# Two attention layers on eight cores: the vector engine's work of a tile in another order, and Q's softmax divided after attend

## The edit

Q's exponentials are written to QZ by ACT and are transposed undivided. C4 gets a seventeenth column of ones for each token, so that attend also gives the sum of Q's exponentials. The output of attend then takes 17 columns for 16 and two PSUM banks for one; some other PSUM tiles move for it. DVE transposes all 17, takes the reciprocal of the last, and POOL multiplies. In DVE's order, `gn_end` and the attention input of a new image come first in an iteration, K^T comes ahead of the fold of the statistics, and the input for tile t+3 comes last.

```diff
--- before.py
+++ after.py
@@ -113,28 +113,32 @@
 
         XQ = [sb("XQ0", [P, CH, N])[:], TS[:]]
 
-        RA, RB, E = ([[sb(f"{n}{w}{i}", [P, U, C]) for i in range(2)] for w in (Q, KEY)] for n in ("RA", "RB", "E"))
-        peak, total, rtotal = (sb(n, [P, 2, 2, U, HEADS]) for n in ("peak", "total", "rtotal"))
+        RA, RB = ([[sb(f"{n}{w}{i}", [P, U, C]) for i in range(2)] for w in (Q, KEY)] for n in ("RA", "RB"))
+        E = [sb(f"E{i}", [P, U, C]) for i in range(2)]
+        peak = sb("peak", [P, 2, 2, U, HEADS])
+        total, rtotal = (sb(n, [P, 2, U, HEADS]) for n in ("total", "rtotal"))
+        o_rtotal = sb("o_rtotal", [P, 2, U * HEADS])
         KZ = [sb(f"KZ{i}", [P, D, U + 1, HEADS]) for i in range(2)]
         QZ = [sb(f"QZ{i}", [P, HEADS, U + 1, D]) for i in range(2)]
         KT = [sb(f"KT{i}", [P, TH, U * D, TL]) for i in range(2)]
         QT = [sb(f"QT{i}", [P, TH, U * HEADS, TL]) for i in range(2)]
         VT = [sb(f"VT{i}", [P, TH, D, TL]) for i in range(2)]
+        o_sums = [sb(f"o_sums{i}", [P, D + 1, U * HEADS]) for i in range(2)]
         o_sb = [sb(f"o_sb{i}", [P, D, U, HEADS]) for i in range(2)]
         lin_sb = [sb(f"lin_sb{i}", [P, CH, C]) for i in range(2)]
         last_x = sb("last_x", [P, CH, C])
         V4 = sb("V4", [P, TB, TH, D, TL])
-        C4 = sb("C4", [P, TB, TH, D, TL])
+        C4 = sb("C4", [P, TB, TH, D + 1, TL])
 
         pairs = [ctx.enter_context(nc.psum_tensor(f"pair{i}", [P, U * BANK], F32)) for i in range(4)]
         banks = [pair[:, c * BANK:(c + 1) * BANK] for pair in pairs for c in range(2)]
         CV = [pairs[b * CH:(b + 1) * CH] for b in range(B)]
         L1 = [banks[b * 4:(b + 1) * 4] for b in range(B)]
-        QB, CT, OT, W = banks[2:6]
-        SPARE = banks[7]
-
-        kv_pair = [pairs[3 if t.t == 2 else 0] for t in TILES]
-        q_bank = [W if t.t == 2 else QB for t in TILES]
+        QB, CT, SPARE, W = banks[2:6]
+        OT = pairs[3]
+
+        kv_pair = [pairs[2 if t.t == 2 else 0] for t in TILES]
+        q_bank = [banks[6] if t.t == 2 else QB for t in TILES]
         KV = [pair[:].rearrange("p (u w n) -> p u w n", u=U, w=2) for pair in kv_pair]
 
         xr_loaded = [[sem(f"xr_loaded{b}{q}") for q in range(PIECES)] for b in range(B)]
@@ -159,9 +163,8 @@
         peak_done = (sem("peakq_done"), sem("peakk_done"))
         sub_done = (sem("subq_done"), sem("subk_done"))
         exp_done = (sem("expq_done"), sem("expk_done"))
-        sum_done = (sem("sumq_done"), sem("sumk_done"))
-        rsum_done = (sem("rsumq_done"), sem("rsumk_done"))
-        div_done = (sem("divq_done"), sem("divk_done"))
+        sum_done, rsum_done, div_done = sem("sum_done"), sem("rsum_done"), sem("div_done")
+        o_turned, o_rsum = sem("o_turned"), sem("o_rsum")
         kt_done, qt_done = sem("kt_done"), sem("qt_done")
         ctx_sum, ctx_done, o_sum, o_done = sem("ctx_sum"), sem("ctx_done"), sem("o_sum"), sem("o_done")
         lin_done, w_done, out_done, last_out = sem("lin_done"), sem("w_done"), sem("out_done"), sem("last_out")
@@ -307,13 +310,16 @@
 
             def attend(t):
                 if t.t:
-                    pe.wait_ge(o_done, t.t)
+                    pe.wait_ge(o_turned, t.t)
+                else:
+                    pe.wait_ge(rot_done[Q], 3)
                 pe.wait_ge(qt_done, t.t + 1)
                 pe.wait_ge(ctx_done, t.t + 1)
                 for s in range(S):
                     for tb in range(TB):
                         tok = tb * S + s
-                        out = OT[tb * SQ:(tb + 1) * SQ, s * TB * D:(s + 1) * TB * D].rearrange("p (b e) -> p b e", b=TB)
+                        at = s // (S // 2) * BANK + s % (S // 2) * TB * (D + 1)
+                        out = OT[tb * SQ:(tb + 1) * SQ, at:at + TB * (D + 1)].rearrange("p (b e) -> p b e", b=TB)
                         last = pe.matmul(out, QT[t.t % 2][:, tok // TL, :, tok % TL], C4[:, :, tok // TL, :, tok % TL],
                                          start=True, stop=True, tile_position=(0, tb * SQ))
                 last.then_inc(o_sum, 1)
@@ -322,7 +328,8 @@
                 if t.t:
                     pe.wait_ge(w_done, t.t)
                 else:
-                    pe.wait_ge(rot_done[Q], 3)
+                    pe.wait_ge(rot_done[KEY], 3)
+                    pe.wait_ge(vt_done, 3)
                 pe.wait_ge(o_done, t.t + 1)
                 for m in range(CH):
                     for u in range(U):
@@ -346,7 +353,7 @@
                     linear(p)
                 context(t)
                 if t.t == 0:
-                    keep_clock(2, OT)
+                    keep_clock(2, banks[7])
                 if t.t == LAST:
                     keep_clock(2)
                 elif p:
@@ -384,6 +391,11 @@
                     normalize(EV["conv0", b], b, XN[b][:, m, :], X[:, b, m, :], m).then_inc(xn1_done, 1)
 
 
+            act.wait_ge(zeros_done, ZEROS)
+            act.wait_ge(ones_done, 1)
+            for g in range(TB):
+                rows = slice(g * SQ, (g + 1) * SQ)
+                act.activation(C4[rows, g, :, D, :], ones[rows, 0:SQ].rearrange("p (a b) -> p a b", b=TL), ACT.Copy)
             for b in range(B):
                 normalize_pieces(b)
             pointwise_input(0)
@@ -404,7 +416,13 @@
 
             def exp(t, w):
                 act.wait_ge(sub_done[w], t.t + 1)
-                act.activation(E[w][t.t % 2][:], RA[w][t.t % 2][:], ACT.Exp).then_inc(exp_done[w], 1)
+                if w == Q:
+                    if t.t >= 2:
+                        act.wait_ge(qt_done, t.t - 1)
+                    out = QZ[t.t % 2][:, :, 0:U + 1:2, :].rearrange("p m u n -> p u m n")
+                    act.activation(out, RA[w][t.t % 2][:].rearrange("p u (m n) -> p u m n", n=D), ACT.Exp).then_inc(exp_done[w], 1)
+                else:
+                    act.activation(E[t.t % 2][:], RA[w][t.t % 2][:], ACT.Exp).then_inc(exp_done[w], 1)
 
             def spread_v(t, squares):
 
@@ -424,7 +442,7 @@
                 act.wait_ge(ctx_sum, t.t + 1)
                 for cg in range(TB):
                     rows = slice(cg * SQ, (cg + 1) * SQ)
-                    last = act.activation(C4[rows, cg].rearrange("p a e b -> p a b e"),
+                    last = act.activation(C4[rows, cg, :, 0:D].rearrange("p a e b -> p a b e"),
                                           CT[rows, :].rearrange("p (s b e) -> p b s e", s=S, b=TB),
                                           ACT.Copy, scale=SCALE)
                 last.then_inc(ctx_done, 1)
@@ -627,11 +645,11 @@
                 dve.wait_ge(add_done[w], t.t + 1)
                 dve.tensor_reduce(peak[:, t.t % 2, w], softmax_axis(RA[w][t.t % 2], w), AX.X, ALU.max).then_inc(peak_done[w], 1)
 
-            def sums(t, w):
-                dve.wait_ge(exp_done[w], t.t + 1)
-                dve.tensor_reduce(total[:, t.t % 2, w], softmax_axis(E[w][t.t % 2], w), AX.X, ALU.add).then_inc(sum_done[w], 1)
-                dve.wait_ge(sum_done[w], t.t + 1)
-                dve.reciprocal(rtotal[:, t.t % 2, w], total[:, t.t % 2, w]).then_inc(rsum_done[w], 1)
+            def sums(t):
+                dve.wait_ge(exp_done[KEY], t.t + 1)
+                dve.tensor_reduce(total[:, t.t % 2], softmax_axis(E[t.t % 2], KEY), AX.X, ALU.add).then_inc(sum_done, 1)
+                dve.wait_ge(sum_done, t.t + 1)
+                dve.reciprocal(rtotal[:, t.t % 2], total[:, t.t % 2]).then_inc(rsum_done, 1)
 
             def transpose_v(t):
                 if t.t >= 2:
@@ -642,7 +660,7 @@
             def transpose_k(t):
                 if t.t >= 2:
                     dve.wait_ge(ctx_sum, t.t - 1)
-                dve.wait_ge(div_done[KEY], t.t + 1)
+                dve.wait_ge(div_done, t.t + 1)
                 for u in range(U):
                     last = dve.transpose(KT[t.t % 2][:, :, u * D:(u + 1) * D, :].rearrange("p a d b -> p d a b"),
                                          KZ[t.t % 2][:, :, u:u + 2, :])
@@ -651,7 +669,7 @@
             def transpose_q(t):
                 if t.t >= 2:
                     dve.wait_ge(o_sum, t.t - 1)
-                dve.wait_ge(div_done[Q], t.t + 1)
+                dve.wait_ge(exp_done[Q], t.t + 1)
                 for u in range(U):
                     last = dve.transpose(QT[t.t % 2][:, :, u * HEADS:(u + 1) * HEADS, :].rearrange("p a h b -> p h a b"),
                                          QZ[t.t % 2][:, :, u:u + 2, :])
@@ -659,10 +677,14 @@
 
             def transpose_o(t):
                 if t.t >= 2:
-                    dve.wait_ge(lin_done, t.t - 1)
+                    dve.wait_ge(o_done, t.t - 1)
                 dve.wait_ge(o_sum, t.t + 1)
-                dve.transpose(o_sb[t.t % 2][:].rearrange("p e u h -> p e (u h)"),
-                              OT.rearrange("p (t e) -> p e t", e=D)).then_inc(o_done, 1)
+                out = o_sums[t.t % 2]
+                half = TB * S // 2 * (D + 1)
```

(60 more changed lines are left out.)

## What the kernel has to compute

```python
x = x + conv3x3_8_groups(gn(x))       # gn: 32 groups of channels, mean and variance over a group and the image
x = x + conv1x1(gn(x))
for w_qkv, w_lin, b_lin in layers:    # two layers of the same form, 16 heads of 16 channels
    q, k, v = split(tokens(gn(x)) @ w_qkv.T)          # 1024 tokens an image, 256 channels
    q, k = rope(q), rope(k)
    q = softmax(q, axis=-1) * 16 ** -0.5              # over the 16 channels of a head
    k = softmax(k, axis=-2)                           # over the 16 heads
    context = einsum("bnhd,bnhe->bnde", k, v)         # 16 x 16 for every token
    o = einsum("bnhd,bnde->bnhe", q, context)
    x = x + w_lin @ channels(o) + b_lin
```

## Baseline

| what | value |
|---|---|
| time, median of 3 runs | 268.89 us (268.87 to 270.41) |
| the profiled execution: its time, and the span of its slowest core | 269.03 us, 267.1 us |
| PE busy | 239.4 us (90%) |
| DVE busy | 219.4 us (82%) |
| POOL busy | 150.0 us (56%) |
| ACT busy | 138.5 us (52%) |
| mean granted TensorE clock, core 3, of 1 | 0.872 |
| granted clock in 118 to 136 us, in 136 to 154 us, in 226 to 244 us | 0.81, 0.74, 1.00 |
| PE busy in 118 to 136 us, in 136 to 154 us, in 190 to 208 us (18 us each) | 17.88, 13.33, 13.74 us |
| DVE busy in 118 to 136 us, in 136 to 154 us, in 190 to 208 us | 17.27, 17.07, 15.11 us |
| one tile on the chain of waits: context, linear, q, attend, kv | 1.19, 2.32, 2.10, 1.19, 4.42 us |
| DVE's sum of one operand of a tile, its reciprocal | 681 ns, 350 ns |
| POOL's division of one operand of a tile | 1058 ns |

### Its profile

How to read it: one execution, slowest core, us unless ns; L and a number is a source line. 1 busy time by engine, 2 the same in 40 slices (tenths; PEclk the granted TensorE clock), 3 DMA queues, 4 the chain that set the end, 5 groups by cost and what they waited for, 6 DMA issues and landing times.

```text
span 267.1 us, 7448 instructions; the slowest of 8 cores (265.7 to 267.1 us)
## 1 busy us (share of the span) xinstructions
PE 239.4 (90%) x3154; PEld 145.3 (54%) x3154; DVE 219.4 (82%) x472; ACT 138.5 (52%) x231; POOL 150.0 (56%) x146
## 2 busy tenths in 40 slices
PE   0889999999999899999998499999985999989784
PEld 0347554454564757567483367585643576575452
DVE  2584968999997679999999968999998598999832
ACT  1022030167017658695682935685838286875840
POOL 9101016135371757768676547667776478697771
PEclk9999999998888888888888778888886889999999
DMA  6965360041000000000000000000010011010112
GB/s 159 294 166 110 110 199 0 0 104 56 0 0 2 2 1 4 4 0 2 2 2 0 0 4 0 2 2 4 2 39 0 2 43 40 2 42 3 41 42 79
DMA packets 5248, 10.45 MB, mean 39 GB/s; under 512 B 736, under 2 KB 2784, under 8 KB 5216
## 3 DMA queue, kind: packets, MB, share of 16 engines
q1 hardware_dynamic: 5216, 9.98, 12.8%
HBM read 7.88 MB, written 2.10 MB: 37 GB/s over the span
## 4 chain that ended last, share of the span: by engine, by line
PE 56%; DVE 15%; ACT 12%; issue 9%; POOL 3%; DMA 3%; SPq 0%; ACTq 0%; DVEq 0%; POOLq 0%
PE pair L290 19%; PE pair L280 10%; PE pair L329 8%; PE pair L304 6%; PE pair L248 6%; ACT C L427 5%; PE pair L317 4%; ACT V L417 4%; PE pair L255 3%; DMA XR<-xr 3%; ACT E L407 2%; DVE KT L647 2%; DVE total L632 1%; DVE x_bn L508 1%; DVE RA L618 1%
## 5 line engine op out<-in xcount | busy, mean ns | idle before, releaser
L290 PE MATMUL pair<-wq_sb,XN 128*128 128x512 f32 x128 | 69.0, 689 | 0.0
L427 ACT ACTIVATE C<-pair 32x512 f32<-32x512 f32 x64 | 40.5, 633 | 53.6 <-PE pair L304 53.0
L794 POOL TENSOR_TENSOR RA<-RA,RB 128x512 f32<-128x512 f32 x32 | 40.5, 1276 | 17.4 <-DVE RB L620 17.4
L799 POOL TENSOR_TENSOR RA<-RA,peak 128x512 f32<-128x512 f32 x32 | 34.0, 1063 | 19.5 <-DVE peak L628 19.5
L290 PEld LDWEIGHTS pair<-wq_sb,XN 128*128 128x128 f32 x128 | 26.4, 215 | 30.5 <-issue 29.0
L417 ACT ACTIVATE V<-VT 32x512 f32<-32x512 f32 x64 | 40.2, 628 | 1.1
L329 PE MATMUL pair<-o_sb,wl_sb 128*128 128x256 f32 x128 | 36.2, 432 | 1.6 <-ACT lin_sb L439 1.6
L379 ACT ACTIVATE XN<-X,norm 128x256 f32<-128x256 f32 (+1 forms) x36 | 21.8, 659 | 27.8 <-DVE norm L492 27.8
L255 PE MATMUL pair<-ones 128*128 128x512 f32 x50 | 26.7, 676 | 7.5 <-DMA XR<-xr 7.5
L329 PEld LDWEIGHTS pair<-o_sb,wl_sb 128*128 128x128 f32 x128 | 25.6, 211 | 8.0 <-ACT lin_sb L439 2.4
L407 ACT ACTIVATE E<-RA 128x512 f32<-128x512 f32 x32 | 20.2, 632 | 18.3 <-POOL RA L799 17.9
(11 more groups left out here) (63 smaller groups left out, 342.2 us busy)
## 6 DMA issues: line engine op xcount, KB each, us to landing
XR<-xr SPq DMA_DIRECT2D x8, 306.0 KB, 8.3
X<-x SPq DMA_DIRECT2D x4, 512.0 KB, 6.6
y<-lin_sb SPq DMA_DIRECT2D x7, 256.0 KB, 2.7
wq_sb<-wq SPq DMA_DIRECT2D x2, 768.0 KB, 5.0
w_sb<-w SPq DMA_DIRECT2D x1, 640.0 KB, 8.5
wl_sb<-wl SPq DMA_DIRECT2D x2, 256.0 KB, 5.5
w_sb<-w SPq DMA_DIRECT2D x1, 256.0 KB, 2.8
rope_sb<-rope SPq DMA_DIRECT2D x1, 256.0 KB, 5.7
```

The costliest lines, as they stand in the source:

```text
L290: last = pe.matmul(kv_pair[t.t][:, u * BANK:(u + 1) * BANK], XN[t.batch][:, k, t.j * C + u * P:t.j * C + (u + 1) * P], wq_sb[:, t.layer, k ...
L427: last = act.activation(C4[rows, cg].rearrange("p a e b -> p a b e"), CT[rows, :].rearrange("p (s b e) -> p b s e", s=S, b=TB), ACT.Copy, ...
L794: pool.tensor_tensor(ra, ra, RB[w][t.t % 2][:], ALU.add).then_inc(add_done[w], 1)
L799: pool.tensor_tensor(ra, ra, spread(peak, t, w), ALU.subtract).then_inc(sub_done[w], 1)
```

## Timing with the edit

Change in run time: +1.4%.

| | before | after |
|---|---|---|
| median time | 269.65 us (4 runs, 268.87 to 271.82) | 273.49 us (4 runs, 272.94 to 274.56) |
| ratio of after to before | | 1.0142, 95% interval 1.0098 to 1.0185 |
| span of the slowest core, profiled | 267.1 us (core 3; core 1: 266.9) | 271.1 us (core 1) |
| start of context of tile 14, over the 8 cores | 243.8 to 244.7 us | 240.7 to 242.9 us |
| from there to the end of the core's span | 21.9 to 22.7 us | 27.4 to 29.1 us |

The change made the kernel 1.4% slower. The last two lines hold the finding: up to tile 14 the new kernel is ahead, by 1.8 us on core 1 (242.87 us for 244.62) and by 3.1 us on the median of the eight cores, and then it loses 5.4 to 7.0 us in the last two tiles, 6.3 us on the median.

What follows compares the result with a forecast made beforehand. TensorE was taken to set the pace mid-loop, about 11.2 us a tile, apart from two stops for a norm. Sum: 268.9 - 9 (stops) - 1.5 (K^T) + 1.2 (attend) + 2.1 (end) = 261.7 us, range 258 to 266 us.

Steps and rivals of the forecast that it cites:

- The cost of the end: Behind the last attend: reciprocal 0.35 us and POOL product 1.06 us, with handovers 1.6 us; linear before waits 0.5 us; 2.1 us added.
- the two stops: Attention loop, TensorE waiting where a new image's tiles need the previous layer's norm: 4.5 us off each, 9 us in all.
- the input directly behind the norm: At each stop, DVE makes the input right after the norm; norm about 0.5 us sooner, Q's transpose about 0.8 us later behind it.
- K^T earlier: Loop start and last tiles: without Q's sum and reciprocal, K^T comes 0.5 to 1 us sooner, 1.5 us off in all.
- Wider matmuls in attend: Attend in 16 tiles: 68 columns for 64, 1/16 of 1.19 us each, 1.2 us added.
- The strongest way to a slower kernel: Each linear waits some 0.5 us for POOL's output scaling, stops shrink only 1 us each: 276.7 us; over 1% slower given 0.06.

## Review

### Why the prediction was wrong

The forecast was 261.7 us, 7.2 us faster; measured were 273.49 us for 269.65 us. **The main cause of the slower time is the end.** Dividing the output on POOL behind attend makes the last two tiles about 5 us longer. From the context of tile 14 to the end of a core's span the kernel took 21.9 to 22.7 us before and 27.4 to 29.1 us after. With the division left out in these two tiles alone, and the rest of the change kept, it took 22.4 to 22.9 us. The median span of a core then fell from 267.15 to 262.0 us at a mean granted clock near 0.97, where the kernel before takes 263.2 us. Near 0.87, the clock of the timed runs, it was 266.2 us on six cores, for 270.65 us of the changed kernel as timed and 267.2 us before. Up to tile 14 the change had gained too little to pay for the end, 1.8 us on the slowest core and 3.1 us on the median one.

- **The cost of the end was put at 2.1 us; it is 5.4 us, and 6 to 7 us where the clock falls.** This is the step that turned the sign. The forecast had the chain of one reciprocal and one product, and half a microsecond for the linear before. On a core whose clock stays at full (core 4), the linear of tile 14 starts 0.9 us later behind its context than before (9.58 us for 8.70), the last linear 1.95 us later behind its attend (4.14 for 2.19 us), with small delays 3.0 us in all; the product takes 1.27 us, not the 1.06 us of K's division. What was missed altogether is POOL's own queue: 2.3 us for the input of the last sum and 1.65 us for tile 14's residual now wait for the division. Put ahead of it, they gave about 2 us back (25.2 us for 27.3 us from the context of tile 14 to the end, medians of the cores at full clock). And on six of the eight cores the clock fell behind the pause ahead of the linear of tile 14, which took up to 3.49 us for 1.97 us. Extra matmuls in the pauses kept the clock on every core, but on chips where it fell on few cores anyway, and the median span stayed (267.5 us, and 267.15 us without them).
- **4.5 us were to come off each of the two stops, the waits of TensorE for a new image's norm; on the median core 1.1 us came off the first, and the second became 0.6 us longer.** From the context ahead of the first stop to the next context the kernel took 16.1 to 16.9 us before. After, it took 15.1 us on five cores and 16.3 us on three, core 1 among them. For the second stop it was 15.8 us before and 16.4 us after on seven of eight cores. The step that failed: "the input directly behind the norm" starts Q's projection. The projection waits as well for the rotation that frees its only PSUM bank, and this now comes behind the input; the trace names the rotation as what ended TensorE's wait (150.87 us), with the input done at 148.20 us. So the projection starts 7.0 us behind the context ahead of the first stop, as before, and 7.2 us for 6.6 us at the second. The 1.1 us go with the clock: on the five cores the projection took 2.36 us, and on the other three 2.7 to 3.4 us, where before it took 3.4 to 3.8 us. The norm, which was to come 0.5 us sooner, comes 0.4 and 0.8 us later, counted from the context of the tile before (14.2 us for 13.8 us, and 14.2 us for 13.4 us, core 1). The wait for the rotation is plain in the code of the kernel before. A second bank for these two projections was not tried.
- **K^T earlier: 1.5 us were forecast, about 2.9 us came.** The two tiles in which the fold had stood ahead of K^T, each the one before a stop, took 12.51 us from context to context and now take 11.45 and 11.38 us, 2.2 us in all, and the first tile takes 8.78 us for 9.51 us (core 1). This is the main gain of the middle. The forecast had it at the start of the loop and in the last tiles, and not at the folds. In the last tiles ahead of tile 14 nothing came: 10.82 and 10.20 us before, 10.12 and 10.88 us after.
- **Wider matmuls in attend: 1.2 us, the right size.** Attend takes 1.28 us for 1.19 us. A tile in the middle takes 11.30 us where before every other one took 11.22 us and the rest 11.41 us, so the sum over these tiles hardly moved.
- **The input of tile t+3 at the end of DVE's order was not in the forecast at all.** There it runs beside POOL's residual. In the attention loop one such input takes 910 ns on the mean, where it took 489 to 504 ns, and it stands ahead of the rotation, from which the next tile's chain starts. At a clock of 1.00 in the middle this one position costs 8.65 us (267.15 us, and 258.5 us with it put back). At 0.81, the clock of the middle in the timed runs, TensorE's own work of a tile hides it: with the input put back a tile took 10.1 us at 1.00 and 11.3 us at 0.81, and the changed kernel takes 11.3 us there as well. What the position costs in the whole kernel at that clock is not shown; the medians are 2.0 us apart (272.8 and 270.8 us), but the spans overlap. DVE's saving of one sum a tile meets the same limit: with DVE's old order a tile needs 10.13 us at 1.00, less than TensorE's 11.3 us at 0.81.
- **The strongest way to a slower kernel** was named as POOL's product holding up each linear. In the middle it does not: of 16 linears four wait for it (core 1), one at each stop, for 1.4 us, and the last two, for 2.0 and 1.8 us.

The Trainium skill (SBUF — State Buffer, "SBUF: two separate sides") says that VectorE and GpSimd share a pair of SBUF ports, which one of them holds for a whole instruction, and its page VectorE: DVE Perf Modes ("Mode 2×_2P") that a `tensor_scalar` in f32 can use both read ports when it reads and writes SBUF. The trace agrees: two inputs took 2.02 us beside a POOL instruction of 1.29 us and 0.92 us without it.

### What to carry to other kernels

Moving a division behind a product takes work off an engine in every tile, and puts it on the chain that ends the kernel, where nothing overlaps it: price the last tile by itself, with all that queues behind the moved instruction on its new engine. Before an instruction is moved ahead, list every wait of what it is to release (here the PSUM bank, freed by a rotation), since it starts with the last of them. And look at what the other engine runs at the new place: the same DVE instruction took 0.91 us on the mean beside POOL and 0.50 us elsewhere; how much of that shows depends on which engine sets the pace, and this was not the same at each granted clock.

### What the runs showed of the hardware

- The granted clock in the middle of the same kernel was 0.81 on the chip of the first timings and 1.00 on most cores of the chips of the experiments, and in one execution it was 0.81 on some cores and 1.00 on the others. It decides which engine bounds a tile: the changed kernel took 11.3 us a tile at 0.81 and 11.4 us at 1.00, but with one input put back it took 11.3 us at 0.81 and 10.1 us at 1.00.
- In the changed kernel the clock fell on six of eight cores behind a pause of 1.98 to 2.05 us ahead of the linear of tile 14, and stayed on the other two behind one of 1.94 and 1.97 us; behind the pause of 1.6 us of the kernel before it stayed on all eight. On another chip it stayed on six of eight cores behind pauses of 1.95 to 2.01 us, so the length of the pause does not decide it alone. The same eight matmuls took from 1.97 to 3.49 us. The Trainium skill (TensorE: Matmul & The Clock Gate, "What's actually happening") names two levels, 1.2 and 2.4 GHz, set by how busy the array has been. The trace agrees: the clock on core 1 was 0.50 from 265 to 267 us, in the last linear, which took 3.51 us for 1.97 us.
- Beside POOL's `tensor_tensor` one `tensor_scalar` of 128x256 in f32 took up to 1.58 us, where the longest before had been 0.63 us.
